# Five of eight attention heads through byte transposes, and the first FFN chunk prepared while attention ends

### What is the reference?

```python
# x (8,256,512), ctx the same, 16 heads of 32; fake quantisation to 8 bits of q, k, v and of the softmax
q, k, v = fq(layernorm(x) @ Wq + bq), fq(ctx @ Wk + bk), fq(ctx @ Wv + bv)
attn = fq_unsigned(softmax(q @ k.T))            # 2048 queries x 2048 keys for each of 16 heads
x = x + (attn @ v) @ Wp + bp
y = layernorm(x).astype(e4m3)
gate, up = y @ e4m3(w_gating[0]), y @ e4m3(w_gating[1])     # 512 -> 2048, bf16 out
x = x + e4m3(gelu(gate) * up) @ e4m3(w_linear)              # 2048 -> 512
```

### What does the change do?

In every second group of four heads a third head goes as bytes, so that five in eight do. The buffer for transposed words has three places where it had two. TensorE's products, and the steps of ScalarE and VectorE that belong to them, come one head later, and the residual is added in the next tile row. The pieces of the weights are rounded half a row earlier, but for the first. The FFN's weights, y and rows lie in memory that attention has, so that the first weights, the first four row blocks of x1 and their y are made in attention's last microseconds; the transposes of y go to the DMA, and the normalisation of the later rows is spread over the hidden blocks of the first chunk.

```diff
 PAIRED = (0, 1)
+PAIRED_MORE = (0, 1, 2)
+WORDS = 3
...
+def ffn_layout(k3T):
+
+    wg = k3T[:, 0:2 * DC, :].rearrange("p (a c) f -> p a c f", a=2)
+    wl = k3T[:, 2 * DC:3 * DC, :].rearrange("p h (k d) -> p (h k) d", d=D)
+    return wg, wl, k3T[:, 3 * DC:4 * DC, :]
...
-        wordsT = sb("wordsT", [P, 2, NT // 2, P], U16)
-        Wp = sb("Wp", [P, DC, D], FP32)
+        wordsT = sb("wordsT", [P, WORDS, NT // 2, P], U16)
+        Wp = x1c[:, LATE:NT, :]
...
-        staged = sb("staged_scores", [P, STAGES, KEYS], FP32)
+        staged = x1c[:, 0:LATE, :].rearrange("p (s a) d -> p s (a d)", s=STAGES)
...
+        def pairs_of(G):
+
+            return PAIRED_MORE if G % 2 == 0 else PAIRED
+
         def paired(T):
 
-            return T % GROUP in PAIRED
+            return T % GROUP in pairs_of(T // GROUP)
...
+        def first_piece(t):
+
+            return 2 * t + (t > 1)
...
+                def x1_rows_in(c):
+
+                    sp.dma_start(x1c[:, c * FIRST_ROWS:(c + 1) * FIRST_ROWS, :],
+                                 x1_d[c * BANK:(c + 1) * BANK, :].rearrange("(a p) d -> p a d", p=P)).then_inc(s_x1c[c], 16)
...
-                        wait(sp, s_split, i - 1)
-                        sp.dma_start_transpose(wordsT[:, i % 2, :, :], prob_at(j, KEYS // 2)).then_inc(s_probT[j], 16)
+                        wait(sp, s_split, i - WORDS + 1)
+                        sp.dma_start_transpose(wordsT[:, i % WORDS, :, :], prob_at(j, KEYS // 2)).then_inc(s_probT[j], 16)
...
+                    if T + 2 == TILES:
+                        sp.wait_ge(s_x1out, 16 * LATE)
+                        x1_rows_in(0)
+                    if h == 4 and t > 1:
                         residual_in(t - 1)
...
                 residual_in(NT - 1)
-                sp.wait_ge(s_x1out, 16 * LATE)
-                sp.dma_start(staged[:, :, :].rearrange("p s (a d) -> p (s a) d", d=D),
-                             x1_d[0:LATE * P, :].rearrange("(a p) d -> p a d", p=P)).then_inc(s_again, 16)
+                for c in range(1, LATE // FIRST_ROWS):
+                    x1_rows_in(c)
+                for t in range(FIRST_ROWS):
+                    sp.wait_ge(s_y16, t + 1)
+                    sp.dma_start_transpose(yT[:, :, t * P:(t + 1) * P], y16[t]).then_inc(s_y0, 16)
...
-                    for j in PAIRED:
+                    for j in pairs_of(G):
...
-                    round_weights(2 * t)
+                    round_weights(first_piece(t))
                     split(NG * t + 1)
                     if t > 0:
                         biased_residual(t - 1)
+                    if t == 1:
+                        round_weights(first_piece(t) + 1)
                     split(NG * t + 2)
-                    round_weights(2 * t + 1)
+                    if t + 1 < NT:
+                        round_weights(first_piece(t + 1) - 1)
                     split(NG * t + 3)
                 store(NT - 2)
                 biased_residual(NT - 1)
...
-                    if c == DC - 1:
-                        pe.wait_ge(s_xb, t + 1)
-                        nc.tensor.matmul(pm[:, :], ident[:, :], xres[:, :], start=False, stop=True,
-                                         skip_group_check=True).then_inc(s_proj, 1)
+
+                def add_residual(t):
+
+                    pe.wait_ge(s_xb, t + 1)
+                    nc.tensor.matmul(pm[:, :], ident[:, :], xres[:, :], start=False, stop=True,
+                                     skip_group_check=True).then_inc(s_proj, 1)
...
-                    if t > 0 and h in (1, 2):
-                        if h == 1 and t > 1:
+                    if t > 1 and h == 0:
+                        add_residual(t - 2)
+                    if t > 0 and h in (2, 3):
+                        if h == 2 and t > 1:
                             pe.wait_ge(s_x1, t - 1)
-                        if h == 1 and t == 1:
+                        if h == 2 and t == 1:
                             pe.wait_ge(s_attn, 2)
-                        pv(NG * t - 2, h - 1)
-                    if 0 < t < NT and h == 3:
+                        pv(NG * t - 2, h - 2)
...
-                        if h == 7:
+                        if h == 8:
...
+                def late_stats(c):
+
+                    for t in range(c * FIRST_ROWS, (c + 1) * FIRST_ROWS):
+                        row_stats(NT - LATE - 1 + t, t)
+                        moments(NT - LATE - 1 + t, t)
+
+                late_stats(0)
+                dve.wait_ge(s_kept, NT - LATE - 1 + FIRST_ROWS)
+                nc.vector.tensor_scalar(x1_mv[:, 0:FIRST_ROWS, 1], x1_mv[:, 0:FIRST_ROWS, 1], EPS, None, ALU.add).then_inc(s_var, 1)
+                late_stats(1)
+                dve.wait_ge(s_std, 1)
+                nc.vector.reciprocal(rstd[:, 0:FIRST_ROWS], std[:, 0:FIRST_ROWS]).then_inc(s_rstd, 1)
                 normalise(NT - 1)
-                for i, t in enumerate(STATS_LATE):
-                    row_stats(NT - LATE - 1 + i, t)
-                    moments(NT - LATE - 1 + i, t)
+                dve.wait_ge(s_rstd, 1)
+                dve.wait_ge(s_wr, WN)
+                for t in range(FIRST_ROWS):
+                    nc.vector.tensor_scalar(y8[t], x1c[:, t, :], x1_mv[:, t, 0:1], rstd[:, t:t + 1],
+                                            ALU.subtract, ALU.mult, saturate=False).then_inc(s_y8, 1)
+                    if t > 0:
+                        dve.wait_ge(s_y8, t)
+                        nc.vector.tensor_copy(y16[t - 1], y8[t - 1]).then_inc(s_y16, 1)
+                dve.wait_ge(s_y8, FIRST_ROWS)
+                nc.vector.tensor_copy(y16[FIRST_ROWS - 1], y8[FIRST_ROWS - 1]).then_inc(s_y16, 1)
+                late_stats(2)
...
-                    if t > 1 and h == 0:
+                    if t > 1 and h == 1:
...
-                    if t < NT and h == 7:
-                        weight_magnitudes(2 * t)
-                    if t < NT and h == 9:
+                    if t < NT and h == (3 if t == 1 else 7):
+                        weight_magnitudes(first_piece(t))
+                    if t == 1 and h == 9:
+                        weight_magnitudes(first_piece(t) + 1)
+                    if t < NT and h == 10:
                         scaled(t, 0)
-                    if h == 10 and t + 1 < NT:
+                    if h == 11 and t + 1 < NT:
                         q_columns(t + 1, 0)
                     if t < NT and h == 13:
                         scaled(t, 1)
-                    if t < NT and h == 15:
-                        weight_magnitudes(2 * t + 1)
+                    if t + 1 < NT and h == 15:
+                        weight_magnitudes(first_piece(t + 1) - 1)
...
+                def ffn_weights_in(i):
+
+                    for a in range(2):
+                        act.dma_start(wg_s[:, a, :, i * (F // W_PARTS):(i + 1) * (F // W_PARTS)],
+                                      wg_d[a, :, i * (F // W_PARTS):(i + 1) * (F // W_PARTS)].rearrange("(c p) f -> p c f", p=P)).then_inc(s_w[i], 16)
+                    n = F // P // W_PARTS
+                    act.dma_start(wl_s[:, n * i:n * (i + 1), :],
+                                  wl_d[n * i * P:n * (i + 1) * P, :].rearrange("(c p) f -> p c f", p=P)).then_inc(s_w[i], 16)
+
                 act.sem_inc(s_q3T, 2)
                 for T in range(TILES):
                     biased(T)
                     exps(T)
                     jobs((T + 1) // H, (T + 1) % H)
-                for h in range(1, 6):
+                act.wait_ge(s_wout, 32 * WN)
+                act.wait_ge(s_scores, 4 * TILES)
+                ffn_weights_in(0)
+                for h in range(1, 4):
+                    jobs(NT, h)
+                act.wait_ge(s_var, 1)
+                nc.scalar.activation(std[:, 0:FIRST_ROWS], x1_mv[:, 0:FIRST_ROWS, 1], ACT.Sqrt).then_inc(s_std, 1)
+                for h in range(4, 7):
                     jobs(NT, h)
                 x1_out(NT - 1)
 
...
-                for c in range(NC):
-                    sp.dma_start(x1[:, c * TT:(c + 1) * TT, :],
-                                 x1_d[c * TC:(c + 1) * TC, :].rearrange("(a p) d -> p a d", p=P)).then_inc(s_x1[c], 16)
-                    if c == 0:
-                        weights(sp, 0)
                 for i in range(1, PIECES):
                     weights(sp, i)
+                c = NC - 1
+                sp.wait_ge(s_x1out, 16 * NT)
+                sp.dma_start(x1[:, c * TT:(c + 1) * TT, :],
+                             x1_d[c * TC:(c + 1) * TC, :].rearrange("(a p) d -> p a d", p=P)).then_inc(s_x1[c], 16)
+                for t in range(TT, NT):
+                    sp.wait_ge(s_y16, t + 1 - TT)
+                    sp.dma_start_transpose(yT[:, :, t * P:(t + 1) * P], y16[:, t - TT, :]).then_inc(s_yT[t // TT], 16)
...
-                nc.scalar.activation(std[:, :], x1_mv[:, :, 1], ACT.Sqrt).then_inc(s_std, 1)
-
-                def y_columns(c):
-                    for t in range(c * TT, (c + 1) * TT):
```

(177 more changed lines are left out.)

1 line of the change is left out of this document (removed).

### What does the profiler show before the change?

How to read it: one execution, slowest core, us unless ns; L and a number is a source line. 1 busy time by engine, 2 the same in 40 slices (tenths; PEclk the granted TensorE clock), 3 DMA queues, 4 the chain that set the end, 5 groups by cost and what they waited for, 6 DMA issues and landing times. The chain is left out here.

```text
span 1141.5 us, 20522 instructions
## 1 busy us (share of the span) xinstructions
PE 909.7 (80%) x7267; PEld 402.7 (35%) x7284; DVE 963.8 (84%) x1608; ACT 863.3 (76%) x1273; POOL 592.7 (52%) x447
## 2 busy tenths in 40 slices
PE   7999997778788777778786787786878634999996
PEld 3444342233333333333333333333333222444442
DVE  4798897999999999999999999998999746676775
ACT  1111154999999998998999998998999705888886
POOL 1121170667877877877678778677786630000000
PEclk9999997677777777886887977867767877999998
DMA  8566523899999989999999999999999959000101
GB/s 266 124 155 155 123 73 92 144 178 179 182 170 194 185 163 199 173 183 185 182 184 182 186 185 183 162 197 154 189 175 167 182 171 334 35 3 36 38 31 44
DMA packets 471013, 175.15 MB, mean 153 GB/s; under 512 B 438656, under 2 KB 449408, under 8 KB 470912
## 3 DMA queue, kind: packets, MB, share of 16 engines
q1 hardware_dynamic: 461968, 148.94, 68.2%
q0 software_dynamic: 7936, 23.08, 6.7%
q10 hardware_dynamic: 1008, 1.84, 0.5%
HBM read 49.15 MB, written 15.60 MB: 57 GB/s over the span
## 5 line engine op out<-in xcount | busy, mean ns | idle before, releaser
L912 ACT ACTIVATE prob<-staged_scores,bias 128x2048 uint8<-128x2048 f32 (+1 forms) x256 | 513.0, 2004 | 50.0 <-DMA wordsT<-prob 29.2
L815 DVE CUSTOM_DVE_ANT_0 staged_scores<-scores_most,zero,stats 128x1536 f32<-128x1536 f32 x256 | 462.6, 1807 | 8.6 <-PE scores_most L726 8.2
L726 PE MATMUL scores_most<-k3T,q3T 96*128 96x512 bf16 x768 | 280.0, 486 | 4.7 <-ACTq L937 4.7
L641 POOL CAST probT<-wordsT 128x2048 uint16<-128x2048 uint8 x128 | 240.5, 1896 | 72.2 <-DMA wordsT<-prob 70.9
L815 DVE CUSTOM_DVE_ANT_0 staged_scores<-scores_last,zero,least 128x512 f32<-128x512 f32 x256 | 207.2, 809 | 45.8 <-PE scores_last L726 14.4
L726 PE MATMUL scores_last<-k3T,q3T 96*128 96x512 bf16 x256 | 123.7, 483 | 111.4 <-DVE floor L815 110.7
L680 PE MATMUL misc<-probT,vint 128*32 128x128 f16 x4096 | 108.9, 269 | 66.6 <-POOL probT L641 41.0
L680 PEld LDWEIGHTS misc<-probT,vint 128*32 128x32 f16 x4096 | 82.1, 120 | 145.2 <-issue 126.8
L726 PEld LDWEIGHTS scores_most<-k3T,q3T 96*128 96x128 bf16 x768 | 88.9, 116 | 110.2 <-issue 69.8
L622 POOL TENSOR_SCALAR w_sig<-w_sig 128x768 f32<-128x768 f32 x32 | 67.9, 2123 | 95.6 <-ACT w_sig L875 95.6
L726 PEld LDWEIGHTS scores_last<-k3T,q3T 96*128 96x128 bf16 x256 | 25.6, 100 | 185.1 <-DVE floor L815 164.9
(11 more groups left out here) (115 smaller groups left out, 1246.8 us busy)
## 6 DMA issues: line engine op xcount, KB each, us to landing
w_in<-in_L_ffn_w_gating_dram POOLq DMA_DIRECT2D x32, 256.0 KB, 3.1
x_in<-in_x_dram SPq DMA_DIRECT2D x16, 256.0 KB, 2.8
cols<-in_x_columns_dram SPq DMA_DIRECT2D x4, 1024.0 KB, 5.8
xres<-in_x_dram SPq DMA_DIRECT2D x16, 256.0 KB, 3.4
w_in<-in_L_ffn_w_linear_dram POOLq DMA_DIRECT2D x32, 128.0 KB, 3.2
wg_scratch<-w_out POOLq DMA_DIRECT2D x32, 128.0 KB, 2.2
x_scratch<-x POOLq DMA_DIRECT2D x16, 256.0 KB, 3.2
x1c<-x_scratch SPq DMA_DIRECT2D x4, 1024.0 KB, 10.5
```

Source lines behind the costliest of these rows:

```text
L641: nc.gpsimd.tensor_copy(halves_out[:, G % GROUPS_KEPT, j, :, :, :], word_bytes[:, i % 2, :, :, :]).then_inc(s_split, 1)
L726: nc.tensor.matmul(out, q3T[0:PARTS * HD, h, :], k3T[0:PARTS * HD, h, u * BANK:(u + 1) * BANK], start=True, stop=True).then_inc(s_scores, 1)
L815: return nc.vector.tensor_tensor_reduce(staged[:, T % STAGES, u * BANK:(u + n) * BANK], scores, zero[:, :].broadcast_to([P, n * BANK]), st ...
L912: nc.scalar.activation(out, src, ACT.Exp, bias=bias[:, T % 2:T % 2 + 1], scale=-1.0, accum_out=sums[:, t % 2, h:h + 1]).then_inc(s_exp, 1)
```

### How fast was the old version?

| | before |
|---|---|
| time, median of 3 runs (range) | 1141.23 us (1139.75 to 1144.53) |
| profiled execution: time / span | 1143.58 / 1141.5 us |
| mean granted TensorE clock | 0.837 of full speed |
| busy: TensorE, VectorE, ScalarE, GpSimd | 909.7, 963.8, 863.3, 592.7 us |
| window 500 to 700 us (attention): VectorE, ScalarE, GpSimd busy | 187.17, 186.82, 153.49 of 200 us |
| the same window: DMA share | 0.98 |
| window 935 to 950 us (between the stages): TensorE, VectorE busy | 0.00, 7.82 of 15 us |
| window 1000 to 1141.5 us (FFN): TensorE, VectorE, ScalarE busy | 131.33, 96.77, 114.70 of 141.5 us |

### What was predicted before the run?

VectorE's two steps were taken to bound attention, about 700 us with small reads and jobs. Gains of 9 (loop), 20 (handover) and 6 (FFN) made 35 us less: 1106 us, range 1092 to 1122.

### What happened to the run time?

New time over old: 0.9768, so faster.

The changed kernel takes 1115.76 us (median of 4 runs, 1114.15 to 1116.55), beside 1141.92 us for the kernel before: a ratio of 0.9768, interval 0.9744 to 0.9792, so 26.2 us less. The profiled execution has a span of 1114.1 us where it had 1141.5.

| stretch | before, us | after, us | difference |
|---|---|---|---|
| before the first VectorE step of attention | 189.88 | 188.86 | -1.0 |
| the loop: from there to the end of the last exponential | 723.56 | 711.90 | -11.7 |
| handover: from there to the first FFN matmul | 41.77 | 32.70 | -9.1 |
| FFN: from there to the end of the span | 186.29 | 180.64 | -5.7 |

A forecast was written before the change was run, and what follows sets the result against it.

The forecast's parts named there:

- 9 in the loop over tiles: Attention loop: most of VectorE's waiting for late scores (12.5 and 4.5 us) goes, some 8 to 10 us.
- 20 in the handover: Where attention meets the FFN: first FFN matmul about 12 us after the last normalisation, not 28; 16 to 20 us in all.
- 6 in the FFN: First FFN chunk: transposes of y leave TensorE and their copies leave ScalarE, about 6 us; spread normalisation gives a little back.
- What bounds the loop: Attention: VectorE's two steps, 1807 and 809 ns a tile, set the pace; 256 tiles take at least about 670 us.
- a twelfth less transposed data: Attention loop: with a third word buffer and later places, takes most of VectorE's waiting, some 8 to 10 us together.
- the feared price: GpSimd in attention: 32 more splits at 1896 ns, 61 us; busy 153 of 200 us, so there is room.
- The strongest way to the other side: Extra splits arrive late, TensorE waits, VectorE loses 0.2 us or more a tile, over 50 us: about 1155 us; slower 0.03.
- The term from the last normalisation to the first FFN matmul: Handover: first FFN matmul about 12 us after the last normalisation where it took 28.
- The term ahead of it: Attention's end: the last rounding of weights no longer stands before the last splits, about 4 us.
- statistics of eight row blocks: Attention's end: eight of the twelve late row statistics fall into VectorE's 12.02 us of idling.

### Why was the prediction right in direction and 10 us too low?

**Outcome and main cause.** The forecast was 1106 us, a gain of 35: 9 in the loop over tiles, 20 in the handover (from attention's last exponential to the first FFN matmul) and 6 in the FFN. Measured were 1115.8 us, a gain of 26; by the traces 11.7, 9.1 and 5.7 us. Two things made the gain, each shown by a run. With only the handover, the first FFN chunk and the places of the weight pieces changed, the kernel took 1129.43 us where the kernel before took 1143.0, which is 14 us less; its trace has 5.6 us of that in the handover and 6.0 in the FFN. The other 12 us came with the third buffer for transposed words and the later places of TensorE's side products (attention times v, transposes of q, projection): the loop went from 722.0 to 711.9 us and the handover from 36.2 to 32.7. The runs, each with the new handover and FFN (a byte head is one whose probabilities are transposed as bytes; GpSimd splits the transposed words):

| byte heads in eight | word buffers | side products | loop, us | ratio to the kernel before |
|---|---|---|---|---|
| 4 | 2 | former places | 722.0 | 0.9877 |
| 4 | 2 | one head later | 720.1 | 0.9867 |
| 4 | 3 | one head later | 707.7 | 0.9772 |
| 5 | 2 | one head later | 733.5 | 0.9952 |
| 5 | 3 | former places | 716.3 | 0.9843 |
| 5 | 3 (the change) | one head later | 711.9 | 0.9768 |

In the loop the third buffer is the main cause: with the later places it is worth 12.4 us at four byte heads and 21.6 at five. The later places alone bring 0.1% with two buffers, which is inside the intervals; with three buffers they bring 0.75%, of which 4.4 us are in the loop and 2.3 in the handover. The fifth byte head, for which the third buffer was added, brought nothing itself.

**What bounds the loop: right.** The prediction said that VectorE's two steps of 1807 and 809 ns set the pace and that only its waits could be won. The steps measure 1807 and 810 ns after the change, the waits for scores from 300 to 900 us fell from 17.0 to 2.6 us, and the loop fell from 723.6 to 711.9 us. The forecast was 8 to 10 us and 11.7 came. The prediction does not speak of ScalarE, which is as full: from 500 to 700 us it is now busy 191.46 us and VectorE 190.19 of 200.

**Which part of the change does it: half wrong.** The prediction named a twelfth less transposed data first among the reasons. With four byte heads in eight and the rest of the change kept, the kernel is as fast (ratio 0.9772 against 0.9768). The DMA share of 0.98 before looked like a bound and was none: with four byte heads and the third buffer it is 1.00 from 500 to 700 us, and the loop is the shortest of all. What held the loop was an order. The transposes are issued by one engine in the program's order; in the kernel before this queue stood 151.1 us until GpSimd had split a word buffer, while GpSimd waited 67.4 us for words and ScalarE 40.8 us for transposes to leave its probability buffers. The kernel before, 185 to 895 us (engine, line, what for: us, times, longest):

```profile
SPq L68 <- POOL probT L641: 151.1, 60, 8.0
...
POOL probT L641 <- DMA wordsT<-prob: 67.4, 52, 3.9
...
ACT prob L912 <- DMA wordsT<-prob: 29.2, 40, 2.7
...
ACT prob L912 <- DMA probT<-prob: 11.6, 15, 4.1
```

With a third buffer the queue still stands 138.5 us, but the two waits behind it are 18.1 us and none. With the third buffer taken away again, at four byte heads, ScalarE waits 31.7 us for transposes and VectorE 16.9 us for scores (with it, none and 6.7). That ScalarE's wait reaches VectorE through TensorE's side products, which wait for steps of ScalarE, is argued; no run shows that path alone. The fifth byte head without the third buffer costs 21 us (1140.62 us, ratio 0.9952).

**The splits on GpSimd: the feared price did not come.** The strongest way to the other side was that 32 more splits, 61 us of GpSimd, arrive late and cost VectorE 0.2 us a tile, over 50 us. GpSimd's splits went from 240.5 to 297.8 us, and its idle time before them from 72.2 to 20.2 us. With two word buffers a part of this came true: the loop grew to 733.5 us, 10 us above the loop before.

**The FFN: right.** About 6 us were forecast from the transposes of y leaving TensorE and their copies leaving ScalarE; the FFN takes 180.6 us where it took 186.3. In the FFN of the kernel before, these transposes kept TensorE busy for 4.6 us, and it waited 4.7 us ahead of them; no run put them back alone. The first chunk shows it (windows: stretch, length, busy us of TensorE's matmuls, its weight loads, VectorE, ScalarE and GpSimd, granted clock, DMA share, GB/s), first the kernel before,

```profile
955.00:970.00 15.00, 10.22 (x66) 4.87 (x66) 12.64 (x28) 12.38 (x23) 0.00 (x0) 0.92 1.07 391
```

then after:

```profile
933.30:948.00 14.70, 14.54 (x55) 6.06 (x56) 7.43 (x16) 10.58 (x19) 0.00 (x0) 0.80 0.99 333
```

TensorE is busy 14.54 of 14.70 us and was busy 10.22 of 15.00. Part of this time runs at a lower granted clock (a mean of 0.80, and 0.92 before), which takes some of the gain back: groups of four matmuls took 1.86 to 1.91 us at first, after 5.1 us of waiting, and 1.03 us from 939.65 us on.

**The step that failed: the size of the handover.** The prediction gave it 16 to 20 us, in two terms. The term from the last normalisation to the first FFN matmul, 28 us to 12, was met: 28.3 to 11.9. No working was given for the 12, and 3 us of it are a wait at the barrier between the stages that was not forecast, so the close hit is partly luck. The term ahead of it, 4 us won because no rounding of weights stands before the last splits, turned into a loss of 7.3 us:

| handover, us | before | after | weights later |
|---|---|---|---|
| last exponential to TensorE's last products with v | 9.1 | 11.8 | 9.7 |
| from there to the normalisation | 4.4 | 9.0 | 7.4 |
| from there to the first FFN matmul | 28.3 | 11.9 | 12.4 |
| sum | 41.8 | 32.7 | 29.5 |

The first loss, 2.7 us instead of 4 us won, is the DMA's. GpSimd was indeed off the path. In its place came transfers: 1 MB of x1 rows was issued at 899.87 us on SP's queue ahead of the last transpose of probabilities, and 1.5 MB of FFN weights at 898.72 us on ScalarE's queue. The issue of the last transpose then stood 9.34 us, and TensorE waited 9.18 us for it. With the weights issued at 910.89 us instead (the last column), it stood 5.69 us, TensorE waited 7.34 us, and the kernel took 1112.02 us (ratio 0.9712). The Trainium skill's page "DMA: Bandwidth & Descriptors", section "Queues, rings and completion order", says that SP and ACT each own one ring on each of the same 16 engines, and that an engine takes turns between the queues that have work. The trace agrees as far as it goes: moving work on ScalarE's queue alone shortened the issue of the transpose on SP's by 3.65 us. What the 1 MB of rows costs was not tried.

The second loss, 4.6 us, is mostly VectorE's own order. The prediction counted on statistics of eight row blocks to fill VectorE's idle time before the last normalisation. The second four waited for their rows until 917.53 us, about when TensorE had ended what the normalisation needs (1.94 us from 915.51, so 917.45); the normalisation came at 921.55. That 4 us is read from the trace; no run moved the statistics alone.

**Open.** From VectorE's last instruction of attention (ends at 930.33 us) to its first of the FFN (933.31 us) it waits 3 us at the barrier; before the change this gap was 0.5 us (943.33 to 943.87). In the trace GpSimd begins to issue its last store of x1 at 929.27 us, and the first load of the FFN is issued at 933.26. In all seven runs with the new handover that distance is 4.0 to 4.3 us, while the gap after VectorE's last instruction varies from 3.0 to 3.7. That points to the store of x1 and not to VectorE as the last thing the barrier waits for; no run moved the store, so it is not shown. Nor was the third buffer tried with four heads and the former places, so what it is worth there is not known.

### What carries over to other kernels?

When a queue issued in order feeds a slower engine through a small ring of buffers, look for the engines that wait behind that queue: here one more buffer was worth 11 to 21 us and ended those waits, though the queue itself stood nearly as long as in the kernel before. Moving a twelfth fewer bytes was worth nothing, though the DMA was busy 97% of the loop without that. When work of the next stage is started in the last microseconds of this one, issue its loads after the last transfer that this stage still needs: this was shown for loads on another queue, and not tried for those on the same one. A step put into an engine's idle time ahead of a critical one must have its inputs by then, or it hands its own wait on; here that is a reading of the trace.

### What did the runs show of the hardware?

GpSimd's splits of 128 x 2048 bytes took 1892 to 1898 ns in every run, with 128 or 160 of them and with two buffers or three, and VectorE's steps 1807 to 1808 and 809 to 810 ns beside them: 57 us more work on GpSimd did not slow VectorE's steps. The issue of one DMA transpose of 16-bit values took 2.3 us in the median of the changed kernel; the last one stood 9.34 us beside 2.5 MB of ordinary copies on two queues, and 5.69 us with the 1.5 MB on the other queue taken away.
